# Windowed attention on one core: scores in 64-row halves, loads and stores by channel half, another order at the start

### What does this kernel compute?

```python
def _gn(v, G=16, eps=1e-5):
    g = v.reshape(B_, H_, W_, G, C_ // G)
    m = jnp.mean(g, axis=(1, 2, 4), keepdims=True)
    s = jnp.var(g, axis=(1, 2, 4), keepdims=True)
    return ((g - m) / jnp.sqrt(s + eps)).reshape(v.shape)

def _forward(x, Wq, Wk, Wv, Wo, bo, pos_emb, scale):
    xh = x.transpose(0, 2, 3, 1)
    q = xh @ Wq
    k = xh @ Wk
    v = xh @ Wv
    q2, k2, v2 = (win(q), win(k), win(v))     # b, 64 positions, 8 heads, 16 windows, 28
    q2 = q2 * scale
    sim = jnp.einsum('bmhid,bmhjd->bmhij', q2, k2) + pos_emb
    attn = jax.nn.softmax(sim, axis=-1)
    o = jnp.einsum('bmhij,bmhjd->bmhid', attn, v2)
    ...
    o = o @ Wo + bo
    ...
x = x + _forward(_gn(x), ...)
```

### What does the change do?

- The scores contract 64 rows (two heads) instead of 128. `k_bd` holds two column slots instead of four, twice as many products stream 64 columns each, and the two halves go to two PSUM banks. One pair of banks serves every step (before, two banks took turns), so the scores of a step wait for the position term of the step before. These waits stand ahead of the last pass of the key projection, not behind it.
- An image is loaded and stored in two pieces by channel half, one piece a step; the store follows its last addition one step sooner.
- The first image's load and statistics come ahead of the weights' splitting, the small loads (positions, bias, scale) are issued from ScalarE's queue, and the weights are staged in other buffers.

```diff
-PV_LAG, OUT_LAG, FINAL_LAG, STORE_LAG = 2, 3, 4, 8
+PV_LAG, OUT_LAG, FINAL_LAG, STORE_LAG = 2, 3, 4, 7
...
-        k_bd = sb("k_bd", [128, 2, HG, HPG, HTOK])
+        k_bd = sb("k_bd", [128, 2, HG, 2, HTOK])
...
-        ps_s = [ps(f"ps_s{n}", [128, UNIT * 32]) for n in range(2)]
+        ps_s = ps("ps_s", [128, 2, 512])
...
-        def rounds(eng, step):
+        def rounds(eng, step, **prepare):
             for t in range(FIRST, LOOP_AT):
+                if f"before_{-t}" in prepare:
+                    prepare[f"before_{-t}"]()
                 step(t, 0)
...
+            load_x(0, 0, 0)
+            load_x(0, 1, 0)
             for kind, w in ((0, wq), (1, wk)):
...
             def step(t, i):
-                b = image_at(t, LOAD_LEAD)
...
+                if t > FIRST + 1:
+                    load_x(image_at(t, LOAD_LEAD), 0, i)
+                    load_x(image_at(t, LOAD_LEAD - 1), 1, i)
...
-                        sp.dma_start(k_bd[p, h % 2, :, hd, :], k_cut[p, h % 2]).then_inc(k_placed[h % 2], 16)
+                        sp.dma_start(k_bd[p, h % 2, :, hd % 2, :], k_cut[p, h % 2]).then_inc(k_placed[h % 2], 16)
+                store_y(image_at(t, -STORE_LAG), 0, i)
+                store_y(image_at(t, -STORE_LAG - 1), 1, i)
...
-                        col = (t2 * HG + hg) * 128
-                        for pr in range(PAIRS):
-                            tok = ((g % 2) * T2 + t2) * TILE + pr * 32
-                            last = nc.tensor.matmul(
-                                ps_s[g % 2][pr * 32:pr * 32 + 32, col:col + 128].rearrange("p (h j) -> p h j", j=32),
-                                q_sb[:, h % QBUFS, hg, tok:tok + 32],
-                                k_bd[:, h % 2, hg, :, tok:tok + 32], start=True, stop=True)
+                        col = (t2 * HG + hg) * 64
+                        for half in range(2):
+                            rows = slice(half * 64, half * 64 + 64)
+                            for pr in range(PAIRS):
+                                tok = ((g % 2) * T2 + t2) * TILE + pr * 32
+                                last = nc.tensor.matmul(
+                                    ps_s[pr * 32:pr * 32 + 32, half, col:col + 64].rearrange("p (h j) -> p h j", j=32),
+                                    q_sb[rows, h % QBUFS, hg, tok:tok + 32],
+                                    k_bd[rows, h % 2, hg, :, tok:tok + 32], start=True, stop=True)
...
+                def score_waits():
+                    g = t + 1
+                    if is_step(g):
+                        if g % 2 == 0:
+                            keys_placed(pe, g // 2, i)
+                            per_step(pe, q_kept, g + 1, i)
+
+                        per_step(pe, biased, g - 1, i)
...
-                    project_qk(u, 1).then_inc(k_done, 1)
-                g = t + 1
-                if is_step(g):
-                    if g % 2 == 0:
-                        keys_placed(pe, g // 2, i)
-                        per_step(pe, q_kept, g + 1, i)
-                    per_step(pe, biased, g - 2, i)
-                    score(g).then_inc(scored, 1)
+                    project_qk(u, 1, score_waits).then_inc(k_done, 1)
+                else:
+                    score_waits()
+                if is_step(t + 1):
+                    score(t + 1).then_inc(scored, 1)
...
-            rounds(pe, step)
+            rounds(pe, step, before_4=weights_split)
...
-            rounds(act, step)
+            rounds(act, step, before_12=load_positions, before_4=weights_split)
...
-            rounds(dve, step)
+            rounds(dve, step, before_11=largest_weights, before_10=split_weights)
```

More of the change, by code:

```diff
@@ L53 @@
 LOOP_END = LOOP_AT + ROUNDS * PERIOD
-LAST = STEPS + STORE_LAG - 4
+LAST = STEPS + STORE_LAG - 3
 def build(nc, x, wq, wk, wv, wo, bo, pos, scale, out):
@@ L69, in build @@
         x_sb = sb("x_sb", [CP, XBUFS, CH, TOK])
-        stage = sb("stage", [128, CH, TOK])
-        sq = stage[0:CP]
+        sq = sb("sq", [CP, CH, TOK])
         part = sb("part", [CP, 2, CH, 2 * G])
@@ L105, in build @@
         wo_s = sb("wo_s", [128, 2, HG, C], F16)
-        wqk_f = sq[:, :, 0:512]
-        wv_f = sq[:, :, 512:512 + C]
-        wo_f = stage[:, :, 512 + C:512 + 2 * C]
+        wqk_f = k_cut[0:CP].rearrange("p a b c -> p (a b c)").rearrange("p (ch c) -> p ch c", ch=CH)[:, :, 0:512]
+        wv_f = k_cut[0:CP].rearrange("p a b c -> p (a b c)").rearrange("p (ch c) -> p ch c", ch=CH)[:, :, 512:512 + C]
+        wo_f = pt_f[:].rearrange("p a c -> p (a c)").rearrange("p (hg c) -> p hg c", hg=HG)[:, :, 0:C]
         bo_sb = sb("bo_sb", [CP, CH])
@@ L117, in build @@
         s_scale = sb("s_scale", [128, 1])
-        pos_sb = sb("pos_sb", [128, HEADS, 2, WIN])
+        pos_sb = sb("pos_sb", [128, 2, T2, HG, 2, 2, WIN])
+        pos_in = sc[:, 0, 0:HEADS * 32].rearrange("p (h c n) -> p h c n", c=2, n=WIN)
         ones = sb("ones", [CP, CP])
@@ L123, in build @@
         ps_out = ps("ps_out", [128, 512])
-        ps_s = [ps(f"ps_s{n}", [128, UNIT * 32]) for n in range(2)]
+        ps_s = ps("ps_s", [128, 2, 512])
         ps_o = ps("ps_o", [128, UNIT * 32])
         ps_tot = ps("ps_tot", [128, 2 * G])
-        x_loaded = [sem(f"x_loaded{s}") for s in range(XBUFS)]
-        y_stored = [sem(f"y_stored{s}") for s in range(XBUFS)]
+        x_loaded = [[sem(f"x_loaded{ch}_{s}") for s in range(XBUFS)] for ch in range(CH)]
+        y_stored = [[sem(f"y_stored{ch}_{s}") for s in range(XBUFS)] for ch in range(CH)]
         weights_loaded = sem("weights_loaded")
@@ L132, in build @@
         pads_zeroed = sem("pads_zeroed")
+        small_loaded = sem("small_loaded")
         w_absmax = sem("w_absmax")
+        pos_spread = sem("pos_spread")
         w_allmax = sem("w_allmax")
@@ L174, in build @@
         ROOT_OPS = 4 * NEWTON
-        N_ZEROED = 7
+        N_ZEROED = 8
         def wait(eng, s, n, i, per_round):
@@ L231, in in_x_order @@
             return ap.rearrange("p (u c n) -> p u n c", u=T2 * HG, n=WIN)
-        def unit_pairs(ap):
-            return ap.rearrange("p (t c) -> p t c", t=T2)
         block = ctx.enter_context(nc.Block())
@@ L239, in _, with load_x, store_y @@
         def _(sp):
-            sp.wait_ge(zeroed, N_ZEROED)
             n_w = 0
+            def load_x(b, ch, i):
+                if b is None:
+                    return
+                c = slice(ch * CP, ch * CP + CP)
+                wait(sp, y_stored[ch][b % XBUFS], 16 * (b // XBUFS), i, 16)
+                sp.dma_start(x_sb[:, b % XBUFS, ch],
+                             x[b + i * XBUFS, c].rearrange("p y z -> p (y z)") if isinstance(i, int)
+                             else x[bass.ds(b + i * XBUFS, 1), c].rearrange("o p y z -> p (o y z)")
+                             ).then_inc(x_loaded[ch][b % XBUFS], 16)
+            def store_y(b, ch, i):
+                if b is None:
+                    return
+                c = slice(ch * CP, ch * CP + CP)
+                per_step(sp, final, 4 * b + 3, i)
+                sp.dma_start(out[b + i * XBUFS, c].rearrange("p y z -> p (y z)") if isinstance(i, int)
+                             else out[bass.ds(b + i * XBUFS, 1), c].rearrange("o p y z -> p (o y z)"),
+                             x_sb[:, b % XBUFS, ch]).then_inc(y_stored[ch][b % XBUFS], 16)
             def load_weights(dst, src):
                 sp.dma_start(dst, src).then_inc(weights_loaded, 16)
+            load_x(0, 0, 0)
+            load_x(0, 1, 0)
             for kind, w in ((0, wq), (1, wk)):
@@ L253, in _ @@
                 n_w += 1
+            sp.wait_ge(zeroed, N_ZEROED)
             for hg in range(HG):
@@ L258, in _ @@
                     n_w += 1
-            for pr in range(PAIRS):
[L260 to L267, removed]
-            def step(t, i):
-                b = image_at(t, LOAD_LEAD)
[L271 to L276, removed]
+            assert n_w == N_WEIGHTS
+            def step(t, i):
+                if t > FIRST + 1:
+                    load_x(image_at(t, LOAD_LEAD), 0, i)
+                    load_x(image_at(t, LOAD_LEAD - 1), 1, i)
                 g = t - 1
@@ L282, in step @@
                                      pt_f[pr * 32:pr * 32 + 32, g % 2, :]).then_inc(p_placed[g % 2], 16)
[L283 to L288, removed]
                 u = t + PROJ_LEAD
@@ L294, in step, with split_product @@
                         p = slice(hd * DP, hd * DP + DP)
-                        sp.dma_start(k_bd[p, h % 2, :, hd, :], k_cut[p, h % 2]).then_inc(k_placed[h % 2], 16)
+                        sp.dma_start(k_bd[p, h % 2, :, hd % 2, :], k_cut[p, h % 2]).then_inc(k_placed[h % 2], 16)
+                store_y(image_at(t, -STORE_LAG), 0, i)
+                store_y(image_at(t, -STORE_LAG - 1), 1, i)
             rounds(sp, step)
-            for s in range(XBUFS):
-                sp.wait_ge(y_stored[s], 16 * ((B - s + XBUFS - 1) // XBUFS))
+            for ch in range(CH):
+                for s in range(XBUFS):
```

(100 more changed lines are left out.)

### Where does the old version spend its time?

One profiled execution on the slowest core, in us unless ns is written; L12 is line 12 of the kernel. 1 busy time (PEld: TensorE's weight loads), 2 busy tenths in 40 slices (PEclk: granted clock), 3 DMA queues, 4 the chain that ended last, 5 costly groups with the idle time before them and its releaser, 6 DMA issues.

```text
span 3757.8 us, 134137 instructions
## 1 busy us (share of the span) xinstructions
PE 3678.7 (98%) x51712; PEld 2734.5 (73%) x51712; DVE 3038.3 (81%) x5019; ACT 2998.7 (80%) x5380; POOL 2015.3 (54%) x3207
## 2 busy tenths in 40 slices
PE   4999999999999999999999999999999999999998
PEld 2777777777777777777777777777777777777776
DVE  5888888888888888888888888888888888888875
ACT  5888888888888888888888888888888888888874
POOL 3555555555555555555555555555555555555553
PEclk9999999999999999999999999999999999999999
DMA  3555555555555555555555555555555555555544
GB/s 81 128 139 146 131 137 146 139 132 141 138 141 135 141 144 132 137 140 145 132 138 143 141 131 143 141 137 135 141 144 132 137 139 146 131 139 141 143 119 117
DMA packets 247888, 511.55 MB, mean 136 GB/s; under 512 B 58577, under 2 KB 59025, under 8 KB 247441
## 3 DMA queue, kind: packets, MB, share of 16 engines
q1 hardware_dynamic: 247440, 504.40, 52.8%
HBM read 118.31 MB, written 117.44 MB: 63 GB/s over the span
## 4 chain that ended last, share of the span: by engine, by line
issue 36%; POOL 23%; DVE 15%; ACT 10%; DMA 7%; PE 5%; SPq 3%; POOLq 1%; DVEq 0%; ACTq 0%
POOL sc L661 6%; ACT xn L439 6%; POOL xlo L669 6%; POOL newton L643 5%; DVE part L566 3%; POOL sc L673 3%; DMA out_y<-x_sb 3%; DVE sc L595 3%; DMA p_bd<-pt_f 3%; DVE pt_f L608 2%; SPq L281 2%; DVE x_sb L578 2%; DVE sm L620 2%; ACT ohi L481 2%; POOL rstd L643 2%
## 5 line engine op out<-in xcount | busy, mean ns | idle before, releaser
L661 POOL TENSOR_TENSOR sc<-sc,mx 128x512 f32<-128x512 f32 x512 | 536.5, 1048 | 941.6 <-DVE mx L602 941.6
L439 ACT ACTIVATE xn<-x_sb,norm_add,norm_mul 112x128 f32<-112x128 f32 x2048 | 1020.6, 603 | 5.8 <-POOL norm_add L654 5.8
L673 POOL TENSOR_TENSOR sc<-sc,rs 128x512 f32<-128x512 f32 x512 | 536.4, 1048 | 625.6 <-DVE rs L622 625.2
L306 PE MATMUL ps_out<-ohi,wo_s 128*112 128x256 f16 x4096 | 721.5, 278 | 1.8 <-DVE x_sb L578 1.8
L306 PE MATMUL ps_q<-xhi,wqk 112*128 112x512 f16 x2048 | 611.0, 380 | 12.3 <-POOL xlo L669 11.3
L590 DVE TENSOR_TENSOR olo<-ps_o,ohi 128x512 f16<-128x512 f32 x512 | 353.7, 691 | 321.8 <-ACT ohi L481 305.8
L306 PE MATMUL ps_k<-xhi,wqk 112*128 112x512 f16 x2048 | 609.3, 379 | 0.0
L335 PEld LDWEIGHTS ps_s<-k_bd,q_sb 128*32 128x32 f32 x16384 | 416.0, 109 | 216.3 <-issue 216.3
L347 PE MATMUL ps_o<-p_bd,v_sb 128*32 128x128 f32 x16384 | 542.6, 273 | 19.0 <-DMA p_bd<-pt_f 18.5
L306 PE MATMUL ps_v<-wv_s,xhi 112*128 112x224 f16 x4096 | 560.4, 259 | 0.0
L669 POOL TENSOR_TENSOR xlo<-xn,xhi 112x1024 f16<-112x1024 f32 x256 | 548.6, 2143 | 14.7 <-ACT xhi L450 14.7
(11 more groups left out here) (69 smaller groups left out, 5854.0 us busy)
## 6 DMA issues: line engine op xcount, KB each, us to landing
k_bd<-k_cut SPq DMA_DIRECT2D x1024, 128.0 KB, 3.5
p_bd<-pt_f SPq DMA_DIRECT2D x2048, 64.0 KB, 2.1
x_sb<-in_x SPq DMA_DIRECT2D x128, 896.0 KB, 6.0
out_y<-x_sb SPq DMA_DIRECT2D x128, 896.0 KB, 5.1
stage<-in_L_conv_Wq SPq DMA_DIRECT2D x2, 98.0 KB
stage<-in_L_conv_Wk SPq DMA_DIRECT2D x2, 98.0 KB
stage<-in_L_conv_Wv SPq DMA_DIRECT2D x2, 98.0 KB
stage<-in_L_conv_Wo SPq DMA_DIRECT2D x8, 24.5 KB
```

The lines of the kernel that those rows point to most:

```text
L306: last = nc.tensor.matmul(dst, w_parts(a, ch), x_parts(c, ch), start=(n == 0), stop=(n == 3 * chunks - 1))
L439: nc.scalar.activation(xn[:, b % 2, :, c4, :, :, nw].rearrange("p r c q -> p q r c"), x_sb[:, b % XBUFS].rearrange("p ch (nh r w) -> p (ch ...
L661: nc.gpsimd.tensor_tensor(rows, rows, mx[:, t % 2].unsqueeze(2).broadcast_to(by_row), ALU.subtract).then_inc(shifted, 1)
L673: nc.gpsimd.tensor_tensor(rows, rows, rs[:, t % 2].unsqueeze(2).broadcast_to(by_row), ALU.mult).then_inc(probs, 1)
```

### What were the times without the change?

| | before |
|---|---|
| time, median of three | 3757.5 us (3756.2 to 3759.33) |
| the profiled execution's own time | 3759.67 us |
| its span in the trace | 3757.8 us |
| PE busy | 3678.7 us (98%) |
| PEld busy (weight loads, beside PE) | 2734.5 us (73%) |
| VectorE (DVE) busy | 3038.3 us (81%) |
| ScalarE (ACT) busy | 2998.7 us (80%) |
| GpSimd (POOL) busy | 2015.3 us (54%) |
| score products: PE busy, instructions | 553.4 us, 16384 |

### What did the forecast say?

TensorE was taken to bound the steady state. Per step 0.39 us (scores) plus 0.05 (waits) less 0.04 (stalls) gave 0.40 us, times 512 is 205 us; with 8 us at the start, 3757 - 213, about 3545 us, range 3490 to 3710.

### What happened to the run time?

Faster: a run takes 1.6% less time than it did.

The changed kernel takes 3697.44 us (median of four, 3697.02 to 3700.2) against 3756.85 us on the same chip: 0.9844 of the time before, 95% interval 0.9827 to 0.9861. That is 59 us less; 213 us were forecast.

What follows compares the result with a forecast made beforehand.

Steps and rivals of the forecast that it cites:

- the scores bound the step through TensorE: Steady state: TensorE, busy 98% of the span at 7.17 us a step, sets the time; scores hold it 0.89 us.
- two row halves run side by side and a batch of eight takes half as long: Scores on TensorE: eight half-length instructions make a batch, lasting half of the present 0.11 us.
- all eight batches go on like that, 0.50 us in all: Scores on TensorE: 8 batches give 0.44 us, 64 starts 0.45 us; taken as 0.50 us, saving 0.39 us a step.
- moving the scores' waits ahead of the last pass of the key projection saves 0.05 us a step: Between last key product and first score: of some 0.09 us there, 0.05 us a step counted as gain.
- the shorter step costs 0.04 us of stalls on the other engines: Steady step: 0.04 us taken from the gain for stalls, since VectorE would be at 88% of the shorter step.
- the loads and stores count for nothing since their bytes stay the same: Split image loads and stores: they change no amount of data, so nothing was counted for them.
- the start gives 8 us: Kernel start: first projection, at 51.3 us before, expected 8 us sooner with the first image's statistics ahead of the weights.
- it could end slower, at about 4170 us, if 64 instructions cost 28 ns each: Scores on TensorE: 64 instructions at 28 ns take 1.78 us, 0.89 us a step more; slower overall given chance 0.12.

### Why was the prediction wrong in its size?

The prediction had the direction right and forecast 213 us where 59 us came. The main cause is that the scores shrank from 0.89 to 0.78 us a step and not to 0.50 us. The first 32 product instructions of a step started at the rate that was assumed, within 238 ns, but the last of the other 32 started only 404 ns later, and the next kind of product 146 ns after that. Between the two traces this term gave 56 us (110 ns a step), where 200 us were counted. And what the shorter scores gave reached the end only because the stores were also moved a step sooner. That 3697 us lies inside the stated range of 3490 to 3710 us is luck: its upper end stood 165 us above the sum, and no term of the sum leads there.

- **That the scores bound the step through TensorE: right.** With the scores alone put back to 128 rows the kernel took 0.9962 of the time before, against 0.9844 with all of the change: the narrower scores are worth 44 us beside the rest of the change.
- **That two row halves run side by side and a batch of eight takes half as long: right for the first 32 product instructions.** They start 6.7 ns apart within a batch, and from the second batch on a new one begins every 56 ns, as assumed.
- **That all eight batches go on like that, 0.50 us in all: the step that failed.** The trace before showed four starts in 30 ns and never more than 12 products in flight, so nothing in it showed a limit at 32. After the change products in flight climb to 32 in the trace. The 33rd starts 267 ns after the first, and the last at 642 ns, where 0.45 us was forecast; then come 146 ns to the next product, where 89 ns were usual and 0.05 us was left. With half the columns the same 64 products still took 0.70 us, with exactly 32 in flight at the pause, and the 33rd moved 27 ns sooner, as the first product ended that much sooner. With the scores parted into two runs of 32, the weighted values between them, each run started all its products in 238 ns. So it is mainly the number in one run that costs: the data don't, and half the columns took off 83 of 788 ns.
- **What sets the limit and the pace behind it stays open.** A limit of 32 in flight fits the pause up to the 33rd product. It doesn't explain what follows: from the 34th on the products start 10.6 ns apart on average, though never more than 25 are in flight. The Trainium skill gives TensorE a queue of 64 instructions (page "TensorE: Matmul & The Clock Gate", section "Architectural detail: the array is 16× 32×32, not 1× 128×128"). A queue of that depth would hold 32 loads and 32 products, which fits the peak of 32 products; but the trace has at most 41 loads and products under way at once (55 with half the columns), so it doesn't show that this queue is what fills. That ready instructions run out and come in more slowly from there on is a rival for that second part, and no run tests it.
- **What follows the scores was left out of the sum.** The weighted values behind 64-row products take 24 ns longer to the output projection (median 1011 against 987 ns), so 110 ns less became 86 ns: 44 us, and not 200.
- **That moving the scores' waits ahead of the last pass of the key projection saves 0.05 us a step: wrong.** From the start of the last key product to the first score the median is 309 ns before and after, and also with the waits moved and the old scores. So moving them gained nothing; the gap lies in the passage to the other kind of product.
- **That the shorter step costs 0.04 us of stalls on the other engines: not seen where TensorE waited before.** The mean distance from the first score to the first weighted value exceeded its median by 45 ns a step before and by 14 ns after.
- **That the loads and stores count for nothing since their bytes stay the same: right for the split, wrong for the stores' place, and the largest omission.** With loads and stores as before (one piece, the store a step later) and all else changed, the kernel took 0.9974 of the time before: 49 us of the gain were lost, and TensorE waited 38.3 us for the placed probabilities against 6.5 us. With one piece again, but the store a step sooner and last in the step's list, it took 0.984, as with the change. So the split itself is worth nothing measurable here. What counts is that two steps and not one lie between an image's store and the load into the same buffer: SyncE's queue waited 551 us in all for stores to land with one step, 66 us with two. In the stretch that was read, the queue issues nothing else while it waits, and the image that it then loads goes ahead of the probabilities' copies: these were issued right behind a load, from 2017.55 us on, and the products that read them waited until 2025.55 us, though such copies land in 2.5 us by the median in the changed kernel. The Trainium skill says that a DMA engine takes the descriptors of a ring in their order, though a later one may finish its write before an earlier one ("DMA: Bandwidth & Descriptors", section "Queues, rings and completion order"). The trace of that stretch agrees: the image's 4 KB packets start from 2018.1 us on, and no 2 KB packet, the size of the copies', starts before 2021.4 us.
- **The two gains don't add up.** The scores are worth 44 us with the sooner store, and the sooner store 49 us with the new scores, but both with the new start only 59 us. With the store a step later the kernel kept 10 us of the gain, about what the new start gives by itself: the shorter scores then brought next to nothing. Before the change the same queue made TensorE wait 18.5 us; with the shorter step the old order costs 38.3 us.
- **That the start gives 8 us: nearly right.** The first projection began at 40.8 us instead of 51.3 us.
- **That it could end slower, at about 4170 us, if 64 instructions cost 28 ns each: it didn't happen.** They took 12 ns each, 788 ns in all. The sum behind that time was also off: 0.89 us times 512 steps is 456 us, which leads to some 4200 us.

### What carries over to other kernels?

When an instruction is cut into twice as many smaller ones, count how many of them stand in one run, and don't go on from the rate of the first few: here the first 32 short products started within 0.24 us and the next 32 took 0.40 us. Before a gain on the bounding engine is booked, read the waits of the issuing queue too: a wait that stands there unseen (575 us before the change) can turn into the bound's own wait when the step gets shorter. Leave more time between a store and the load that reuses its buffer than the store takes to land (here about 5 us for 896 KB), or the transfers behind them pay.

### What did the runs show of the hardware?

- Float32 product instructions for different strips and row halves start 6.7 ns apart, each with its weight load; with 64 rows by 32 columns of weights eight ran side by side, in batches 56 ns apart.
- In a run of 64 such products never more than 32 were in flight, and the 33rd started 27 ns behind the first one's end, with 64 columns (267 behind 240 ns) and with 32 (240 behind 213 ns).
- A change in the kind of product costs time by itself: 309 ns from the last 512-column product (216 ns to the next of its own kind) to the first score, and the first batch of four weighted values takes 133 ns behind 64-row scores and 109 ns behind 128-row ones.
